# Second attention and first third of the experts' stage in another order; small splits handed between VectorE, ScalarE and GpSimd

## The chip, the cores and the metric

The kernel runs as one program on the eight cores of one Trainium2 chip. Each core has its own 4 of the 32 sequences; weights are the same on all, and nothing is exchanged. The metric is the device time in microseconds (us) of the slowest core: a median of 212.32 us over three runs (228.7, 210.72 and 212.32). One more execution was profiled.

## The reference

Four layers on x of shape 32 x 128 x 128 in float32, with a context of 32 x 77 x 96. Cut to what is computed:

```python
x = x + xattn0(layernorm(x), ctx)      # 16 heads of 64; softmax(q k^T / 8) v, then @ Wo + bo
x = x + moe0(layernorm(x))             # 16 experts, top 4 of 2 groups, squared relu, plus a shared expert
x = x + xattn1(layernorm(x), ctx)      # as the first, with other weights
x = x + ffn1(layernorm(x))
# ffn1(y): q, k, v = y @ Wq + bq, y @ Wk + bk, y @ Wv + bv     (one head of 128)
#          y = y + softmax(q k^T / sqrt(128)) v @ Wo + bo
#          gates = softmax(y @ Wg + bg)                        (8 experts, all of them used)
#          return y + sum_e gates[e] * (relu(y @ W1[e] + b1[e]) @ W2[e] + b2[e])
```

## The kernel before, in words

Every engine runs a list of instructions that is written out by hand. Engines meet through semaphores alone, so an instruction that waits holds up all that stands behind it on its engine.

A product of float32 matrices is made of three products: both operands are split into a high part (rounded to fp32r, an operand form of TensorE) and a low part (the rest), and high*high, high*low and low*high are added in PSUM (`split3`, L75 to L80). So nearly every operand needs a rounding copy ("hi") and a subtraction ("lo"): `kp` are keys with the query weights folded in, `f_w` the experts' weights, `f_hh` and `f_hl` the two parts of the hidden activations, `xh` and `xl` those of the transposed tokens, `f_qk` Wq and Wk of the last layer.

**Second attention** (`L` = 1). Eight items j, one for each sequence and half of the heads, go through a pipeline of slots k (`slot` on each engine). In slot k VectorE does `sums` of item k-1 (row sums of the exponentials and their reciprocal, L1495, L1497), `maxima` of item k (L1482) and `below_maxima` (L1489); ScalarE copies the transposed weights of item k-2 from PSUM (`x_pT`, L1132), rounds one piece of experts' weights (`w_hi`, L1098), copies the attended values (`x_oT`, L1137), then does the exponentials of item k (L1126); GpSimd multiplies by the reciprocal (`normed`, L1931) and makes the low part of a weight piece (`w_lo`, L1924); TensorE transposes the weights of item k-2 (L517), makes the scores of item k (L78 to L80), and the attended values of item k-2 (L535). In slots 5, 6 and 9 it projects (L565). `x1_fill` (PE, DVE) and `x1_before`, `x1_after` (ACT) put further work into the slots: keys of a head pair, values, tokens, and for the last layer the transposes of small weights (`f_rows`, `f_wv`, `f_bv`, L825 to L827) with their copies to SBUF (`f_cols`, `f_wvT`, `f_vo`) and the split of Wq and Wk (`f1_small_split`, L1704).

**Experts' stage** (`f1`). 32 steps s: `f1_up(s)` on TensorE, a relu on ScalarE, the high part (ScalarE for even s, VectorE for odd), the low part (`f1_lo`, L1796, VectorE), and `f1_down(s)`, which stands three steps later in TensorE's list. The first 16 steps take half of the tokens at a time. Woven into the first third is the one-head attention of the second pair of sequences (`f1_tokens_T(1)`, `f1_qk(1)`, `f1_v(1)`, `f1_scores(1)`, ... `f1_hidden_T(1)`, `f1_logits(1)`); steps from 8 on use the result. GpSimd makes low parts of weight pieces 8 to 15 and adds the scaled outputs of the experts up (`f_acc`, L2018). Piece 10 and 11 are those that the steps 4 to 7 need. `residual` adds the layer's residual into x, which the last addition reads.

SyncE issues the loads; the 13 small ones of the last layer (L385) stand after the second piece of its weights.

Of the kernel before, what the change touches and what calls it, by code (L numbers as in the profile page):

```python
# [63 lines left out]
RING1, LAG1 = 4, 3  # L64

# [92 lines left out]
def network(nc, a, out):  # L158
    with ExitStack() as ctx:
# [128 lines left out]
        M = sems("f1_", "t_psum t_sb small_hi small_lo xnT_psum xT_sb xT_hi xT_lo xnb qk_psum qk_sb v_psum v_sb "  # L288
# [14 lines left out]
        def w_unit(n):  # L303
# [9 lines left out]
                  {(1, True): 6, (1, False): 7})  # L313

        def values_bank(L, n):
            if n < (2, 6)[L]:
                return (6, 7)[n] if L == 0 else (5, 6, 0, 1, 2, 3)[n]
            return 7 if n % 2 else 5
# [76 lines left out]
        def _(pe):  # L395
# [124 lines left out]
            def attended(L, j):  # L520
# [65 lines left out]
            def values_of(L, k, ahead):  # L586
# [6 lines left out]
                elif L == 1:  # L593
                    pe.wait_ge(X[1]["xnT_lo"], NPAIR)
                else:
                    pe.wait_ge(X[0]["v_sb"], n - 1)
# [10 lines left out]
            def bank5_filled(L, k):  # L607
# [5 lines left out]
                return X[1]["v_sb"], 7 if k == 1 else 0  # L613
# [190 lines left out]
            def x1_fill(k, ahead):  # L804
# [3 lines left out]
                values_of(1, k, ahead)  # L808
# [36 lines left out]
            def f1_qk(pr):  # L845
# [3 lines left out]
                if pr == 0:  # L849
                    pe.wait_ge(M["small_hi"], 1)  # L850
                    pe.wait_ge(M["small_lo"], 1)
# [90 lines left out]
            def f1_bias2():  # L942
# [3 lines left out]
                pe.wait_ge(M["small_lo"], 2)  # L946
# [144 lines left out]
        def _(act):  # L1091
# [237 lines left out]
            def f1_gates_T(pr):  # L1329
                act.wait_ge(M["gT_psum"], pr + 1)  # L1330
                act.wait_ge(M["small_hi"], 5)
# [30 lines left out]
            def f1():  # L1362
                f1_relu(0)
                f1_tokens(1)
                f1_hi(0)
                f1_tokens_sb(1)
                f1_relu(1)
# [6 lines left out]
                f1_exps(1)  # L1374
                f1_relu(4)
# [4 lines left out]
                w_hi(11)  # L1380
                f1_relu(6)
                f1_hidden(1)
# [15 lines left out]
                for s in range(11, CI):  # L1398
                    if s > 11:
                        f1_relu(s)  # L1400
                    if s % 2 == 0:
# [41 lines left out]
        def _(dve):  # L1443
# [65 lines left out]
            def slot(L, k, fill):  # L1509
                if k == 1:  # L1510

                    maxima(L, k)
                if (L, k) == (0, 1):
# [6 lines left out]
                elif k < ITEMS:  # L1520
                    if k != 1:
                        maxima(L, k)
# [196 lines left out]
            def f1_bias2_rows():  # L1719
                dve.wait_ge(M["small_hi"], 5)  # L1720
                V.tensor_copy(b2_h[0:E1], b21[:]).then_inc(M["small_hi"], 1)
                V.tensor_copy(b2_h[LOW:], b21[:]).then_inc(M["small_hi"], 1)
                dve.wait_ge(M["small_hi"], 7)
# [65 lines left out]
            def f1_lo(s):  # L1789
                b = s % RING1  # L1790
                need(dve, M["down"], s + 1 - RING1)
                if s % 2 == 1:
                    dve.wait_ge(M["relu"], s + 1)
                    V.tensor_copy(hh1[:, b], h1[:, b]).then_inc(M["hi_dve"], 1)
                dve.wait_ge(M["hi_dve"] if s % 2 else M["hi_act"], s // 2 + 1)
                V.tensor_tensor(hl1[:, b], h1[:, b], hh1[:, b].bitcast(F32), ALU.subtract).then_inc(M["h_lo"], 1)  # L1796

            def x1_fill(k, ahead):
                if ahead:
                    if k == 0:  # L1800
                        tokens_lo(1, 1)
                        keys_lo(1, 7, KEYS1_BANK[7])
# [5 lines left out]
                if k == 3:  # L1808
                    f1_small_split()
# [13 lines left out]
            def f1():  # L1823
# [5 lines left out]
                f1_bias2_rows()  # L1829
                f1_lo(0)  # L1830
                f1_values(1)
                f1_gates(0)
# [3 lines left out]
                f1_gates_lo(0)  # L1836
                f1_softmax(1)
                f1_lo(3)
                f1_lo(4)
                f1_hidden(1)  # L1840
                f1_lo(5)
                f1_hidden_lo(1)
                f1_lo(6)
# [43 lines left out]
            f0()  # L1887
            keys_lo(1, 4, KEYS1_BANK[4])
            normalise(2, 0)
            keys_lo(1, 5, KEYS1_BANK[5])  # L1890
            tokens_lo(1, 0)
            normalise(2, 1)
            keys_lo(1, 6, KEYS1_BANK[6])
# [7 lines left out]
        def _(pool):  # L1901
# [80 lines left out]
            for k in range(1, ITEMS + 1):  # L1982
# [5 lines left out]
                w_lo(k - 1)  # L1988

# [6 lines left out]
            def residual(pr):  # L1996
                pool.wait_ge(M["x2"], pr + 1)
                xg = by_batch(xb(PAIR * pr, PAIR), PAIR)
                G.tensor_tensor(xg, xg, xn[:, PAIR * pr:PAIR * (pr + 1)], ALU.add).then_inc(M["res"], 1)

# [6 lines left out]
            w_lo(10)  # L2007
            residual(0)
# [51 lines left out]
```

## Time and profile before

| what | value |
|---|---|
| median of three runs | 212.32 us |
| the profiled execution's own time | 212.46 us |
| its span on the slowest core (core 0) | 210.7 us; the other cores 207.7 to 209.3 |
| granted TensorE clock | 1.00 of full speed on every core (0.999 on one) |
| busy: PE, DVE, ACT, POOL | 195.1, 159.7, 133.2, 82.2 us |
| second attention | 104 to 139 us of the span |
| experts' stage | 148 to 208 us |

Times in the text are microseconds from the start of the span. A busy time of PE is modelled and takes in the matmul's way through the array, so a PE that reads busy may still have room: what it can do shows in how close the starts of its instructions stand. The page's chain of work that ended last says which engine's work was last at each point; the waits say who kept whom.

### The profile page before, as it was taken

What the parts mean: (1) busy time and instruction counts of PE and PEld (TensorE: products, weight loads), DVE (VectorE), ACT (ScalarE), POOL (GpSimd) and SP (SyncE); (2) the same over time, 40 slices, a digit from 0 to 9 for tenths busy, and PEclk for the clock granted to TensorE, in tenths of its full rate; (3) what the DMA queues carried; (4) which work ended last, traced back from release to release, by engine and by line L of the source; (5) the groups of instructions that cost most, each with busy time, mean ns of one, the idle gap of its engine ahead of it and who ended that gap; (6) DMA issues with size and microseconds to landing.
All of it is one profiled execution on the core that took longest, in us unless ns stands there. A gap on an engine that the chain in (4) does not pass through costs nothing.

```text
span 210.7 us, 3934 instructions; the slowest of 8 cores (207.7 to 210.7 us)
## 1 busy us (share of the span) xinstructions
PE 195.1 (93%) x1396; PEld 161.0 (76%) x1396; DVE 159.7 (76%) x330; ACT 133.2 (63%) x259; POOL 82.2 (39%) x100
## 2 busy tenths in 40 slices
PE   6998989999999998999879899999898899999994
PEld 1676966789988885667757779789797899778884
DVE  0167978777884898895996965854789798999873
ACT  2157846565661589664568775574687699867840
POOL 0010555244240012670618585574308119943200
PEclk9999999999999999999999999999999999999999
DMA  5998670000041000000233330312200000000001
GB/s 70 242 252 174 202 187 3 2 0 5 0 149 53 0 3 0 0 2 0 64 97 80 103 99 0 104 55 72 74 0 2 3 0 0 3 0 2 0 0 50
DMA packets 15417, 11.33 MB, mean 54 GB/s; under 512 B 3573, under 2 KB 13359, under 8 KB 15399
## 3 DMA queue, kind: packets, MB, share of 16 engines
q1 hardware_dynamic: 15399, 11.10, 20.4%
q8 instruction: 11, 0.18, 0.3%
q14 instruction: 7, 0.06, 0.1%
HBM read 10.83 MB, written 0.26 MB: 53 GB/s over the span
## 4 chain that ended last, share of the span: by engine, by line
PE 58%; DVE 23%; ACT 9%; issue 5%; POOL 2%; DMA 2%; SPq 0%; ACTq 0%; DVEq 0%
PE banks L78 10%; PE banks L79 8%; PE banks L80 8%; PE banks L565 7%; PE banks L535 6%; PE banks L517 4%; DVE f_hl L1796 4%; DVE x_mx L1482 3%; DVE x_prob L1489 3%; DVE kp_l L1543 2%; ACT f_h L1343 2%; DMA raw<-in_L_xattn_Wk 2%; DVE x_rs L1495 2%; PE banks L461 2%; PE banks L436 2%
## 5 line engine op out<-in xcount | busy, mean ns | idle before, releaser
L1796 DVE TENSOR_TENSOR f_hl<-f_h,f_hh 128x512 fp32r<-128x512 f32 x32 | 31.4, 993 | 3.2 <-ACT f_hh L1350 2.6
L1931 POOL TENSOR_TENSOR x_prob<-x_prob,x_ri 128x308 f32<-128x308 f32 x32 | 21.8, 701 | 27.6 <-DVE x_ri L1497 27.5
L1343 ACT ACTIVATE f_h<-banks,f_cols 128x256 f32<-128x256 f32 (+1 forms) x48 | 24.5, 547 | 8.7 <-PE banks L80 8.5
L1924 POOL TENSOR_TENSOR f_w_l<-raw,f_w_h 128x512 fp32r<-128x512 f32 x16 | 21.4, 1336 | 11.7 <-ACT f_w_h L1098 11.1
L78 PE MATMUL banks<-f_hh,f_w_h 128*128 128x256 f32 (+1 forms) x58 | 20.4, 351 | 1.6 <-DVE f_hl L1796 1.0
L1132 ACT COPY x_pT<-banks 77x512 f32<-77x512 f32 x32 | 17.0, 584 | 7.1 <-PE banks L517 6.9
L78 PE MATMUL banks<-xh,f_w_h 128*128 128x256 f32 (+1 forms) x58 | 20.1, 346 | 0.6 <-ACT f_h L1207 0.4
L535 PE MATMUL banks<-x_pT,v 77*64 77x128 f32 x256 | 17.5, 279 | 2.1 <-ACT x_pT L1132 2.1
L79 PE MATMUL banks<-xl,f_w_h 128*128 128x256 f32 (+1 forms) x58 | 19.3, 333 | 0.0
L79 PE MATMUL banks<-f_hl,f_w_h 128*128 128x256 f32 (+1 forms) x58 | 19.3, 333 | 0.0
L80 PE MATMUL banks<-f_hh,f_w_l 128*128 128x256 f32 (+1 forms) x58 | 19.2, 331 | 0.0
L80 PE MATMUL banks<-xh,f_w_l 128*128 128x256 f32 (+1 forms) x58 | 19.2, 331 | 0.0
L517 PE MATMUL banks<-ident,x_prob 128*77 128x128 f32 x128 | 17.6, 276 | 1.1 <-POOL x_prob L1931 1.1
L2018 POOL TENSOR_TENSOR f_acc<-f_acc,f_part 128x256 f32<-128x256 f32 (+1 forms) x10 | 10.6, 1056 | 19.3 <-DVE f_part L1787 10.2
L535 PEld LDWEIGHTS banks<-x_pT,v 77*64 77x64 f32 x256 | 13.6, 136 | 5.8 <-ACT x_pT L1132 3.6
L517 PEld LDWEIGHTS banks<-ident,x_prob 128*77 128x77 f32 x128 | 14.4, 147 | 3.7 <-POOL x_prob L1931 2.8
L565 PE MATMUL banks<-wo,x_oT 128*128 128x128 f32 x128 | 16.5, 280 | 0.0
L1482 DVE TENSOR_REDUCE x_mx<-banks 128x8 f32<-128x616 f32 x16 | 12.5, 781 | 4.5 <-PE banks L80 4.5
L565 PEld LDWEIGHTS banks<-wo,x_oT 128*128 128x128 f32 x128 | 15.1, 192 | 1.0 <-issue 1.0
L78 PEld LDWEIGHTS banks<-f_hh,f_w_h 128*128 128x128 f32 x58 | 10.9, 188 | 6.0 <-DVE f_hl L1796 2.9
L1495 DVE TENSOR_REDUCE x_rs<-x_prob 128x8 f32<-128x616 f32 x16 | 12.6, 784 | 2.7 <-ACT x_prob L1126 2.6
L1117 ACT CAST kp_h<-banks 128x616 fp32r<-128x616 f32 x16 | 10.9, 679 | 5.5 <-PE banks L80 5.4
(244 smaller groups left out, 502.3 us busy)
## 6 DMA issues: line engine op xcount, KB each, us to landing
raw<-in_L_ffn_W SPq DMA_DIRECT2D x8, 512.0 KB, 3.8
wo<-in_L_xattn_Wo SPq DMA_DIRECT2D x2, 512.0 KB, 6.9
raw<-in_L_xattn_Wv SPq DMA_DIRECT2D x2, 384.0 KB, 6.8
raw<-in_L_xattn_Wq SPq DMA_DIRECT2D x2, 256.0 KB, 6.7
f_h<-in_L_ffn_up_w SPq DMA_DIRECT2D x1, 512.0 KB, 8.9
f_h<-in_L_ffn_down_w SPq DMA_DIRECT2D x1, 512.0 KB, 5.5
raw<-in_L_xattn_Wq SPq DMA_DIRECT2D x1, 512.0 KB, 6.7
raw<-in_L_xattn_Wk SPq DMA_DIRECT2D x2, 192.0 KB, 6.2
```

Of the source, the lines that this page charges most:

```text
L78: pe.matmul(out, a_hi, b_hi, start=first, stop=False)
L79: pe.matmul(out, a_hi, b_lo, start=False, stop=False)
L80: return pe.matmul(out, a_lo, b_hi, start=False, stop=last)
L517: last = T.transpose(bank(4 + odd, NK, P, m * P), prob[:, j % 3, HALF * odd + m], ident[:])
L535: last = T.matmul(ps[DH * odd:DH * (odd + 1), at:at + P], v[:, b, h * DH:(h + 1) * DH], pT[:, j % 2, HALF * odd + m], start=True, stop=True)
L565: last = T.matmul(bank(WO_BANK[b], P, P), oT[:, c, b % PAIR], wo[L][:, c * P:(c + 1) * P], start=c == 0, stop=c == NCH - 1)
L1132: S_.copy(pT[:, j % 2, HALF * odd:HALF * (odd + 1)].rearrange("k m t -> k (m t)"), bank(4 + odd, NK, BANK)).then_inc(X[L]["t_sb"], 1)
L1343: last = S_.activation(h1[:, s % RING1, hs], bank(s % 2, P, hs.stop - hs.start, hs.start), ACT.Relu, bias=cols[:, c:c + 1])
L1482: x_steps[L].link(V.tensor_reduce(mx[:, j % 2].rearrange("p (o m) -> p o m", o=2), sim_ps(j), AX_X, ALU.max))
L1796: V.tensor_tensor(hl1[:, b], h1[:, b], hh1[:, b].bitcast(F32), ALU.subtract).then_inc(M["h_lo"], 1)
L1924: G.tensor_tensor(lo[0:rows, ws], raw[0:rows, s, piece * BANK:(piece + 1) * BANK], hi[0:rows, ws].bitcast(F32), ALU.subtract).then_inc(RAW ...
L1931: G.tensor_tensor(prob[:, j % 3, hs], prob[:, j % 3, hs], ri[:, j % 2, hs].unsqueeze(2).broadcast_to([P, HALF, NK]), ALU.mult).then_inc(X[ ...
```

## The change

- **Way into the second attention.** VectorE normalises the tokens before the keys' low part of pair 4; the keys' low parts 6 and 7 and the tokens' low part of the second pair of sequences move behind `below_maxima` of item 0 and `sums` of item 0. ScalarE copies keys 7 and values 6 after the exponentials of item 0, values 7 in slot 3. TensorE makes values 6 in slot 0 and in another bank, values 7 in slot 2.
- **Small copies.** `f1_small_split` is gone from VectorE's slot 3. ScalarE rounds `f_qk_h` in slot 3, GpSimd subtracts `f_qk_l` (slot 5) and writes the zeros of `f_b_h` and `f_b_l` (slot 6). The copies `f_cols`, `f_wvT` and `f_vo` now stand behind those of the transposed attention weights, one slot later by name.
- **First third of the experts' stage.** TensorE transposes the second pair's tokens after `f1_up(1)`; VectorE's split of b2 and its gates' low part stand later; step 3's high part goes from VectorE to ScalarE; ScalarE copies the second pair's hidden tokens before `f1_relu(6)`. The low parts of weight pieces 10 and 11 go from GpSimd to VectorE, and so do both residual additions, which VectorE does after steps 18 and 22.

```diff
+RESIDUAL_AT = (18, 22)
+def hi_on_act(s):
+    return s % 2 == 0 or s == 3
 # PE
             def attended(L, j):
+                    if L == 1:
+                        pe.wait_ge(S["v_sb"], ITEMS - 1)
             def x1_fill(k, ahead):
                 if k == 0 and ahead:
                     tokens_T(1, 1)
                     keys_behind(7)
-                values_of(1, k, ahead)
+                    pe.wait_ge(X[1]["xnT_lo"], 1)
+                    values(1, 6, values_bank(1, 6))
+                if k == 2 and ahead:
+                    pe.wait_ge(X[1]["xnT_lo"], NPAIR)
+                    values(1, 7, values_bank(1, 7))
             def f1():
                 f1_up(0)
-                f1_tokens_T(1)
                 f1_logits(0)
                 f1_up(1)
+                f1_tokens_T(1)
 # ACT
             def x1_before(k):
                 if k == 0:
                     tokens_hi(1, 1)
-                    keys(1, 7, KEYS1_BANK[7])
                     act.wait_ge(F["x_upd"], NPAIR)
-                if k < ITEMS - 1:
-                    w_hi(k)
-                if (k, True) in VALUES[1]:
-                    values(1, VALUES[1][k, True], 5)
-            def x1_after(k):
-                if (k, False) in VALUES[1]:
-                    values(1, VALUES[1][k, False], 7)
                 if k == 3:
+                    values(1, 7, values_bank(1, 7))
+                    act.wait_ge(LD["small1"], 16 * len(f1_small))
+                    S_.copy(qk_h[:], qk1[:]).then_inc(M["qk_hi"], 1)
+                if k == 4:
                     act.wait_ge(M["t_psum"], 1)
                     S_.copy(cols[:], bank(7, P, CI + 2)).then_inc(M["t_sb"], 1)
                     S_.copy(wvT1[:], bank(7, P, 2 * P, P)).then_inc(M["t_sb"], 1)
-                if k == 4:
+                if k == 5:
                     act.wait_ge(M["t_psum"], 2)
                     S_.copy(vo1[:], bank(7, P, 2 * P)).then_inc(M["t_sb"], 1)
+                if k < ITEMS - 1:
+                    w_hi(k)
+            def x1_after(k):
+                if k == 0:
+                    keys(1, 7, KEYS1_BANK[7])
+                    values(1, 6, values_bank(1, 6))
 # DVE
+                if (L, k) == (1, 1):
+                    keys_lo(1, 7, KEYS1_BANK[7])
+                    tokens_lo(1, 1)
+                if k < ITEMS and (L, k) != (0, 1):
+                    maxima(L, k)
                     below_maxima(L, k)
-            def f1_small_split():
-                dve.wait_ge(LD["small1"], 16 * len(f1_small))
-                V.tensor_copy(qk_h[:], qk1[:]).then_inc(M["small_hi"], 1)
-                dve.wait_ge(M["small_hi"], 1)
-                V.tensor_tensor(qk_l[:], qk1[:], qk_h[:].bitcast(F32), ALU.subtract).then_inc(M["small_lo"], 1)
-                V.tensor_scalar(b2_h[:], sel_raw[:, 0:P], 0.0, None, ALU.mult).then_inc(M["small_hi"], 1)
-                V.tensor_scalar(b2_l[:], sel_raw[:, 0:P], 0.0, None, ALU.mult).then_inc(M["small_hi"], 1)
+            def w_lo(piece):
+                s, _, split, hi, lo, at = w_unit(piece // 2)
+                k = piece % 2
+                dve.wait_ge(RAW[s]["hi"], split + k + 1)
+                ws = slice(at + k * BANK, at + (k + 1) * BANK)
+                V.tensor_tensor(lo[:, ws], raw[:, s, k * BANK:(k + 1) * BANK], hi[:, ws].bitcast(F32), ALU.subtract).then_inc(RAW[s]["lo"], 1)
+            def f1_residual(pr):
+                dve.wait_ge(M["x2"], pr + 1)
+                xg = by_batch(xb(PAIR * pr, PAIR), PAIR)
+                V.tensor_tensor(xg, xg, xn[:, PAIR * pr:PAIR * (pr + 1)], ALU.add).then_inc(M["res"], 1)
             def f1():
+                    if s in RESIDUAL_AT:
+                        f1_residual(RESIDUAL_AT.index(s))
 # POOL
                 w_lo(k - 1)
+                if k == 6:
+                    for t in (b2_h, b2_l):
+                        G.tensor_tensor(t[:], sel_raw[:, 0:P], sel_raw[:, 0:P], ALU.subtract).then_inc(M["by_pool"], 1)
+                if k == 5:
+                    pool.wait_ge(M["qk_hi"], 1)
+                    G.tensor_tensor(qk_l[:], qk1[:], qk_h[:].bitcast(F32), ALU.subtract).then_inc(M["by_pool"], 1)
             with_bias(1)
-            w_lo(10)
-            residual(0)
-            w_lo(11)
-            residual(1)
```

VectorE's rows in slots 0 and 1 of the second attention, before (`kp_l` is a keys' low part, `xl` the tokens' low part, `x_mx` the maxima, `x_prob` the subtraction of the maxima, `x_rs` and `x_ri` the sums and reciprocals):

```order
L1543 TENSOR_TENSOR kp_l<-banks,kp_h 128x2x4x77
L1482 TENSOR_REDUCE x_mx<-banks 128x8
L1489 TENSOR_TENSOR x_prob<-banks,x_mx 128x616
L1467 TENSOR_TENSOR xl<-banks,xh 128x256
L1543 TENSOR_TENSOR kp_l<-banks,kp_h 128x2x4x77
L1482 TENSOR_REDUCE x_mx<-banks 128x8
L1495 TENSOR_REDUCE x_rs<-x_prob 128x8
L1497 RECIPROCAL x_ri<-x_rs 128x8
L1489 TENSOR_TENSOR x_prob<-banks,x_mx 128x616
```

and now:

```order
L1502 TENSOR_REDUCE x_mx<-banks 128x8
L1509 TENSOR_TENSOR x_prob<-banks,x_mx 128x616
L1563 TENSOR_TENSOR kp_l<-banks,kp_h 128x2x4x77
L1515 TENSOR_REDUCE x_rs<-x_prob 128x8
L1517 RECIPROCAL x_ri<-x_rs 128x8
L1563 TENSOR_TENSOR kp_l<-banks,kp_h 128x2x4x77
L1487 TENSOR_TENSOR xl<-banks,xh 128x256
L1502 TENSOR_REDUCE x_mx<-banks 128x8
L1509 TENSOR_TENSOR x_prob<-banks,x_mx 128x616
```

Both keys' parts stand one place later each, and the sums of item 0 come before the maxima of item 1.

ScalarE's rows of slot 3 to the start of slot 5, before:

```order
L1132 COPY x_pT<-banks 77x512 x2
L1098 CAST f_w_h<-raw 128x512
L1137 COPY x_oT<-banks 128x4x128
L1126 ACTIVATE x_prob<-x_prob 128x616
L1276 COPY f_cols<-banks 128x34
L1277 COPY f_wvT<-banks 128x256
L1132 COPY x_pT<-banks 77x512 x2
L1098 CAST f_w_h<-raw 128x512
L1137 COPY x_oT<-banks 128x4x128
L1126 ACTIVATE x_prob<-x_prob 128x616
L1280 COPY f_vo<-banks 128x256
L1132 COPY x_pT<-banks 77x512 x2
```

and now:

```order
L1149 COPY x_pT<-banks 77x512 x2
L1139 COPY v<-banks 77x512
L1285 CAST f_qk_h<-f_qk 128x256
L1115 CAST f_w_h<-raw 128x512
L1154 COPY x_oT<-banks 128x4x128
L1143 ACTIVATE x_prob<-x_prob 128x616
L1149 COPY x_pT<-banks 77x512 x2
L1288 COPY f_cols<-banks 128x34
L1289 COPY f_wvT<-banks 128x256
L1115 CAST f_w_h<-raw 128x512
L1154 COPY x_oT<-banks 128x4x128
L1143 ACTIVATE x_prob<-x_prob 128x616
```

The small copies stood between the exponentials and the next `x_pT`; they now stand behind `x_pT`, ahead of the exponentials, and two more copies have come into slot 3.

VectorE's rows in the first third of the experts' stage, from the end of the attention's softmax (`f_att`) to the hidden tokens' low part (`xl`), before:

```order
L1748 TENSOR_TENSOR f_att<-f_att,f_sinv 128x256
L1794 CAST f_hh<-f_h 128x512
L1796 TENSOR_TENSOR f_hl<-f_h,f_hh 128x512 x2
L1754 TENSOR_TENSOR xn<-xn,banks 128x256
L1794 CAST f_hh<-f_h 128x512
L1796 TENSOR_TENSOR f_hl<-f_h,f_hh 128x512
L1759 TENSOR_TENSOR xl<-banks,xh 128x256
```

and now:

```order
L1771 TENSOR_TENSOR f_att<-f_att,f_sinv 128x256
L1819 TENSOR_TENSOR f_hl<-f_h,f_hh 128x512
L1803 TENSOR_TENSOR f_gT<-banks,f_gT 8x256
L1729 TENSOR_TENSOR f_w_l<-raw,f_w_h 128x512
L1819 TENSOR_TENSOR f_hl<-f_h,f_hh 128x512
L1777 TENSOR_TENSOR xn<-xn,banks 128x256
L1817 CAST f_hh<-f_h 128x512
L1819 TENSOR_TENSOR f_hl<-f_h,f_hh 128x512
L1782 TENSOR_TENSOR xl<-banks,xh 128x256
```

One rounding has left the stretch, the gates' low part (`f_gT`) and a weight piece's low part (`f_w_l`) have come into it.

## Rows read from the trace of the kernel before

**Rows 1.** The page: span, and the chain that ended last by engine.

```profile
span 210.7 us, 3934 instructions; the slowest of 8 cores (207.7 to 210.7 us)
PE 58%; DVE 23%; ACT 9%; issue 5%; POOL 2%; DMA 2%; SPq 0%; ACTq 0%; DVEq 0%
```

**Rows 2.** Chain of waits, 97 to 150 us: start, us, what.

```profile
112.77 0.81 DVE x_mx L1482
...
117.72 1.33 DVE f_qk_h L1707
...
122.86 0.35 ACT f_vo L1280
123.22 0.97 ACT x_pT L1132 x2
...
124.23 1.09 PE banks L535 x16
```

**Rows 3.** Timeline, slots 2 and 3: start, us, engine, line, operation, releaser.

```profile
111.18 0.80 DVE L1495 TENSOR_REDUCE x_rs<-x_prob 128x8 f32<-128x616 f32 x1 [0.78 <-ACT x_prob L1126]
...
115.06 1.05 ACT L1132 COPY x_pT<-banks 77x512 f32<-77x512 f32 x2
115.19 0.80 DVE L1495 TENSOR_REDUCE x_rs<-x_prob 128x8 f32<-128x616 f32 x1 [0.78 <-ACT x_prob L1126]
116.00 0.62 ACT L1098 CAST f_w_h<-raw 128x512 fp32r<-128x512 f32 x1
116.14 0.75 DVE L1482 TENSOR_REDUCE x_mx<-banks 128x8 f32<-128x616 f32 x1
117.30 0.59 ACT L1137 COPY x_oT<-banks 128x512 f32<-128x512 f32 x1 [0.68 <-PE banks L535]
117.61 1.28 POOL L1924 TENSOR_TENSOR f_w_l<-raw,f_w_h 128x512 fp32r<-128x512 f32 x1
117.63 1.40 DVE L1707 CAST f_qk_h<-f_qk 128x256 fp32r<-128x256 f32 x1
117.78 0.72 ACT L1126 ACTIVATE x_prob<-x_prob 128x616 f32<-128x616 f32 x1
119.69 0.78 DVE L1495 TENSOR_REDUCE x_rs<-x_prob 128x8 f32<-128x616 f32 x1
```

**Rows 4.** Waits of PE, 149 to 172 us: total, times, longest.

```profile
PE banks L900 <- ACT xT L1322: 1.1, 1, 1.1
PE banks L78 <- DVE f_hl L1796: 0.6, 1, 0.6
PE banks L842 <- DVE xn L1462: 0.6, 1, 0.6
```

**Rows 5.** Timeline, experts' stage: start, us, engine, line, operation, releaser.

```profile
154.46 0.69 DVE L1796 TENSOR_TENSOR f_hl<-f_h,f_hh 128x512 fp32r<-128x512 f32 x1
158.47 2.40 DVE L1796 TENSOR_TENSOR f_hl<-f_h,f_hh 128x512 fp32r<-128x512 f32 x2
159.02 1.31 POOL L1924 TENSOR_TENSOR f_w_l<-raw,f_w_h 128x512 fp32r<-128x512 f32 x1 [8.10 <-ACT f_w_h L1098]
161.13 0.63 DVE L1794 CAST f_hh<-f_h 128x512 fp32r<-128x512 f32 x1
161.79 1.68 DVE L1796 TENSOR_TENSOR f_hl<-f_h,f_hh 128x512 fp32r<-128x512 f32 x1
164.26 0.61 PE L900 MATMUL banks<-f_wg,xT 128*128 128x8 f32 x4 [1.13 <-ACT xT L1322]
186.99 0.69 DVE L1796 TENSOR_TENSOR f_hl<-f_h,f_hh 128x512 fp32r<-128x512 f32 x1
```

**Rows 6.** Chain of waits, 186 to 192 us: start, us, what.

```profile
184.91 1.12 DVE f_hl L1796
...
186.07 0.50 PE banks L78
186.57 0.23 PE banks L79
```

More of the change, by code:

```diff
@@ L127, in f1_step, with rounded @@
     return [(C1 * e + 2 * (i % 2) + j, ts, slice(j * PW, (j + 1) * PW), ys, i % 2 == j == 0, i % 2 == j == 1) for j in range(2)]
+def hi_on_act(s):
+    return s % 2 == 0 or s == 3
+def rounded(s):
+    return sum(hi_on_act(n) == hi_on_act(s) for n in range(s + 1))
 def f0_low_on_dve(i):
@@ L312, in network @@
         VALUES = ({(2, True): 2, (2, False): 3, (3, True): 4, (3, False): 5, (4, True): 6, (4, False): 7},
-                  {(1, True): 6, (1, False): 7})
+                  {})
         def values_bank(L, n):
@@ L317, in values_bank @@
                 return (6, 7)[n] if L == 0 else (5, 6, 0, 1, 2, 3)[n]
+            if L == 1:
+                return n
             return 7 if n % 2 else 5
@@ L528, in attended @@
                     pe.wait_ge(S["xnT_lo"], 1)
+                    if L == 1:
+                        pe.wait_ge(S["v_sb"], ITEMS - 1)
                 else:
@@ L612, in bank5_filled @@
                     return F["wt_lo"], WT_AHEAD.get(k, -1) + 1
-                return X[1]["v_sb"], 7 if k == 1 else 0
+                return X[1]["v_sb"], 0
             def f0_weights_T(q):
@@ L849, in f1_qk @@
                 if pr == 0:
-                    pe.wait_ge(M["small_hi"], 1)
-                    pe.wait_ge(M["small_lo"], 1)
+                    pe.wait_ge(M["qk_hi"], 1)
+                    pe.wait_ge(M["by_pool"], 1)
                     pe.wait_ge(X[1]["sub"], ITEMS - 1)
@@ L945, in f1_bias2 @@
                 pe.wait_ge(M["gT_lo"], NPAIR)
-                pe.wait_ge(M["small_lo"], 2)
+                pe.wait_ge(M["small_lo"], 1)
                 pe.wait_ge(M["gb_sb"], LEAD // 2)
@@ L1365, in f1 @@
                 f1_hi(0)
+                f1_relu(1)
                 f1_tokens_sb(1)
-                f1_relu(1)
                 f1_gate_exps(0)
@@ L1374, in f1 @@
                 f1_exps(1)
+                f1_hi(3)
                 f1_relu(4)
@@ L1380, in f1 @@
                 w_hi(11)
+                f1_hidden(1)
                 f1_relu(6)
-                f1_hidden(1)
                 f1_hi(6)
@@ L1400, in f1 @@
                         f1_relu(s)
-                    if s % 2 == 0:
+                    if hi_on_act(s):
                         f1_hi(s)
@@ L1509, in slot @@
             def slot(L, k, fill):
-                if k == 1:
+                if (L, k) == (0, 1):
                     maxima(L, k)
-                if (L, k) == (0, 1):
                     below_maxima(L, k)
@@ L1791, in f1_lo @@
                 need(dve, M["down"], s + 1 - RING1)
-                if s % 2 == 1:
+                if not hi_on_act(s):
                     dve.wait_ge(M["relu"], s + 1)
                     V.tensor_copy(hh1[:, b], h1[:, b]).then_inc(M["hi_dve"], 1)
-                dve.wait_ge(M["hi_dve"] if s % 2 else M["hi_act"], s // 2 + 1)
+                dve.wait_ge(M["hi_act"] if hi_on_act(s) else M["hi_dve"], rounded(s))
                 V.tensor_tensor(hl1[:, b], h1[:, b], hh1[:, b].bitcast(F32), ALU.subtract).then_inc(M["h_lo"], 1)
@@ L1800, in x1_fill @@
                     if k == 0:
-                        tokens_lo(1, 1)
-                        keys_lo(1, 7, KEYS1_BANK[7])
+                        keys_lo(1, 6, KEYS1_BANK[6])
                     if k == 7:
@@ L1807, in x1_fill @@
                     return
-                if k == 3:
-                    f1_small_split()
                 if k == 6:
@@ L1828, in f1 @@
                 f1_tokens_lo(1)
-                f1_bias2_rows()
                 f1_lo(0)
                 f1_values(1)
+                f1_bias2_rows()
                 f1_gates(0)
@@ L1835, in f1 @@
                 f1_lo(2)
-                f1_gates_lo(0)
                 f1_softmax(1)
                 f1_lo(3)
+                f1_gates_lo(0)
+                w_lo(10)
                 f1_lo(4)
@@ L1842, in f1 @@
                 f1_hidden_lo(1)
+                w_lo(11)
                 f1_lo(6)
@@ L1887, in _ @@
             f0()
+            normalise(2, 0)
             keys_lo(1, 4, KEYS1_BANK[4])
-            normalise(2, 0)
-            keys_lo(1, 5, KEYS1_BANK[5])
             tokens_lo(1, 0)
             normalise(2, 1)
-            keys_lo(1, 6, KEYS1_BANK[6])
+            keys_lo(1, 5, KEYS1_BANK[5])
             for k in range(ITEMS + 1):
@@ L1994, in with_bias @@
                 G.tensor_tensor(xn[:, bs], xn[:, bs], bo1[:].unsqueeze(1).broadcast_to([P, PAIR, P]), ALU.add).then_inc(M["xnb"], 1)
[L1996 to L1999, printed above, removed]
             with_bias(0)
```

13 lines of the change are left out of this document (4 added, 9 removed).

## The prediction, made before the changed kernel ran

> **What bounds the kernel now.** I read the page first. Its chain of work that ended last is 58% TensorE and 23% VectorE [rows 1], so what a freed engine is worth has to be read stretch by stretch: a microsecond counts only where the work that ended last is the work that the change takes away. Next I read the chain of waits over the second attention. The reader is to see there that three of its links are not attention at all: the maxima of item 2 start at 112.77, late, behind TensorE's work on item 0, which waits for GpSimd; VectorE's rounding of Wq and Wk stands in the chain at 117.72; ScalarE's copy `f_vo` at 122.86 stands ahead of the `x_pT` copies for which TensorE's attended values of item 3 wait until 124.23 [rows 2]. From 124.23 to the end of the item's projection TensorE follows on without a gap, so the time at which that row starts is the gauge for the whole attention: what is won up to there moves everything behind it, and what is won on another engine without moving it is lost.
>
> Then the timeline of slots 2 and 3, for what a link costs beyond what would have stood there anyway [rows 3]; then TensorE's waits in the experts' stage, which are only three, 1.1, 0.6 and 0.6 us [rows 4]; then the timeline there, where low parts that take 0.69 alone take far longer beside GpSimd [rows 5]; and last the chain from 186 us, where TensorE takes over for good at 186.07 [rows 6].
>
> **The change part by part.**
>
> *Way into the second attention.* VectorE's sums of item 1 start at 111.18 [rows 3], and one slot later the way from the start of the sums to the maxima is 0.95 (115.19 to 116.14, rows 3). So the maxima of item 2 could have started at 112.13; they started at 112.77 [rows 2], since the scores of item 2 stand in TensorE's list behind the transposes of item 0, and these wait for GpSimd's product of item 0. In the new order VectorE sums item 0 right after its exponentials; two things that stood before it (maxima of item 1, one keys' part) stand behind it. So GpSimd starts well over 0.64 earlier, and TensorE too. But VectorE does the same pieces of work between the start of item 0 and the start of item 2, so it gets to the maxima of item 2 no sooner than its own list lets it. I count the wait, 0.64, less 0.1 for the two parts that now come after the sums: 0.55. Lower bound 0.3, if ScalarE's keys 7 and values 6, now behind the exponentials of item 0, keep VectorE waiting. Upper bound the whole 0.64.
>
> *The split of Wq and Wk leaves VectorE.* The chain shows 1.33 and three smaller rows there, but that isn't what it costs: the exponentials of item 3 ended at 117.78 + 0.72 = 118.50, and VectorE could not have gone on before 118.53. It went on at 119.69 [rows 3]. The gain is 1.16. Of the 1.40 of the rounding most is a wait: it ends at 119.03, just behind GpSimd's row of 117.61 + 1.28 = 118.89.
>
> *`f_vo` behind `x_pT`.* 0.35 off the chain [rows 2].
>
> These three make 0.55 + 1.16 + 0.35 = 2.06. What goes back: ScalarE now has a values copy (as large as an `x_oT`, 0.59) and the rounding of `f_qk` (half a weight piece: 0.31 from 0.62) in slot 3, ahead of the exponentials. Its own list is 1.05 + 0.62 + 0.59 + 0.72 = 2.98 there [rows 3], the slot of VectorE 118.53 - 115.19 = 3.34: 0.36 free, 0.90 added. But the rows overlap (the weight piece starts 0.94 behind an `x_pT` pair of 1.05), about 0.1 for each of six, so it just about fits; `f_cols` and `f_wvT`, which stood behind the exponentials, come ahead of them in slot 4. I take 0.3 back, between 0 and 0.54 + 0.35 = 0.9. **Second attention: 1.75 gained**, between 0.55 + 1.16 - 0.9 + 0.35 = 1.2 and 2.1. What GpSimd gets (`f_qk_l`, two writes of zeros) I cost at nothing: it waited for VectorE's reciprocals ahead of every product, and its low parts there are needed by the last layer only, 15 us later. If that cover failed, the product of item 5 or 6 would be late by at most half a weight piece, 0.64 [from 1.28, rows 3]. The small loads on SyncE are issued as before; ScalarE now waits for them where VectorE did; were they late, all that stands behind on ScalarE would be.
>
> *First third of the experts' stage.* Beside GpSimd's low part at 159.02 and what follows it there, VectorE's two low parts take 2.40 instead of 2 x 0.69, and the next 1.68 instead of 0.69 [rows 5]: 1.02 + 0.99 = 2.01 too much. All four GpSimd rows leave this stretch, so VectorE gets 2.01 back, and a rounding (0.63 at 161.13). It takes on two weight pieces, of the shape of a low part: 2 x 0.69 = 1.38. Net 2.01 + 0.63 - 1.38 = 1.26 less. But what TensorE waits for, 1.1 ahead of the logits at 164.26, is ScalarE's copy of the hidden tokens [rows 4, 5], and ScalarE gets that rounding, 0.62 [as in rows 3], ahead of it. The two stand in series: 1.26 - 0.62 = 0.64 by this count. Moving the tokens' transposes behind `f_up(1)` fills TensorE's wait of 0.6 [rows 4], but makes the second pair's tokens, its queries and its values later by about the length of the step that went ahead, so nothing is left of it. And the split of b2 now stands ahead of the gates, no longer in a wait of VectorE: 0.3 lost. **0.3 gained** is my number; at best all three waits go, 1.1 + 0.6 + 0.6 = 2.3; at worst ScalarE is last throughout, and its added 0.62 is lost.
>
> *Residuals on VectorE* behind steps 18 and 22: free, as long as step 19's low part, which ended at 186.99 + 0.69 = 187.68 [rows 5], ends before its matmuls. These follow step 17's by 0.96 and three triples of 0.70 (three rows of 0.23, rows 6): 186.07 + 3.06 = 189.13. The slack is 1.45, a residual at most 0.69.
>
> **The sum.** 1.75 + 0.3 = 2.05 off the profiled execution's 212.46 (span 210.7 and 1.76 around it): **210.4 us**. That execution lies 0.14 above the median of 212.32; the other undisturbed run shown is 210.72.
>
> **The rule that bears on it.** The rows show a lock rather than a sharing: the rounding of 256 columns took 1.40, beside GpSimd, and ended 0.14 behind it; a rounding twice as large took 0.63 [rows 3, 5]. The Trainium skill says so (SBUF — State Buffer, section "SBUF: two separate sides"): of VectorE with two SBUF inputs, or in a mode with two ports, and GpSimd, the first to start holds the shared ports for the whole instruction and the other is blocked; the trace agrees. The same rule speaks against the change: low parts and residuals on VectorE have two SBUF inputs, so each of them in turn shuts GpSimd out, and waits for it. That is the third rival.
>
> **Rivals.**
> - *All of TensorE's waits go.* VectorE's 2 us back lets the second pair's attention end early enough that the 1.1 vanishes. For it: VectorE's rows from 153 to 163 stand end to end. Against it: the awaited row is ScalarE's, which gets more to do. 212.46 - 1.75 - 2.3 = 208.4. Chance 0.17.
> - *ScalarE becomes the bound.* Its added copies in slots 3 and 4 delay the exponentials, and its extra rounding the hidden tokens: -1.2 and +0.6, 211.9. For it: 0.90 added to 0.36 free [rows 3]. Against: overlap of its rows. Chance 0.17.
> - *Slower: the residuals meet GpSimd's accumulations.* These run on behind step 16, and a residual that waits for one takes up to 0.69 + 0.99 = 1.68 (as the blocked low part, rows 5); its successor, if blocked in turn, 0.99 more. VectorE released TensorE last at 186.07, so it has only the slack of 1.45. From 1.45 us of delay on TensorE pays: twice 2.67 - 1.45 = 1.2, that is 2.4, and if ScalarE gives back the attention too (1.2 of gain, 0.6 of loss), 212.46 - 0.6 + 2.4 = 214.3. Chance 0.06.
> - *The change doesn't move the gauge*: what keeps TensorE's row from starting before 124.23 is something that the chain doesn't name, such as TensorE's own list. 212.4, chance 0.05.
>
> The forecast has 0.55.
>
> **How the numbers follow.** The bounds of the costs give 212.46 - 2.1 - 2.3 = 208.1 to 212.46 - 1.2 + 0.6 = 211.9; the runs of one kernel lie 1.7 us apart (210.72 to 212.46), so I add 0.3 below and 0.5 above: 207.8 to 212.4. The rival that is slower, and about 0.1 of the other cases, lie outside. A change that a measurement of this kernel can tell from none is about 2%, 4.25 us: faster means under 208.1, slower over 216.6. Under 208.1 lies just under half of the first rival and a little of the forecast, 0.11; over 216.6 only an unforeseen stall, 0.03; within 2%: 0.86.
>
> **What would show it.** In the chain of the changed kernel no `f_qk_h` and no `f_vo`; the first L535 row of item 3 (TensorE) at about 122.5 instead of 124.23; the exponentials of item 3 no later than 0.1 behind their subtraction (else ScalarE is the bound). In the experts' stage low parts of 0.69 between 156 and 163, TensorE's wait for the hidden tokens still there, near 1 us; at 184 to 188 no wait of TensorE for `f_hl` beyond today's. The prediction is wrong if the L535 row hasn't moved by 1 us at least, if the wait ahead of L900 is gone, or if the residuals stand in the chain.

## The result, and the profile after

The changed kernel takes 209.26 us (median of 10 runs, 208.81 to 209.96); the kernel before, on the same chip, 212.28 (three of its ten runs lie at 229 and are left out of the ratio). The ratio is 0.9899, with a 95% interval of 0.9871 to 0.9926: 1.0% faster, clear of the noise. The forecast was 210.4, so the time lies in the range, and within 2%; but one of its two gains turned out to be a loss.

What the cores do before the second attention, which the change leaves as it was, ends up to 3 us apart between cores and runs, so times are compared from a mark on the same core: the start of the first experts' output transposes (L740 before, L753 after). From there three stretches follow on, and their sum; each is the same on the four cores read (0, 1, 4 and 5) within 0.1 us in nearly all runs. They are the instrument for all that follows, in us (medians of the four cores):

| kernel | mark to item 3's attended values | from there to the second gate logits | from there to the output sums | mark to output sums |
|---|---|---|---|---|
| before | 25.68 | 40.03 | 40.02 | 105.72 |
| changed | 23.80 | 40.24 | 40.04 | 104.08 |

The attention gained 1.88 (forecast 1.75), the first third of the experts' stage lost 0.21 (forecast: 0.3 gained), and the rest stayed. The 1.64 in all lies within the ratio's interval (209.26 / 0.9899 = 211.4, and of that 0.74% to 1.29%: 1.6 to 2.7 us).

The page of the changed kernel: span, and the chain that ended last, by engine.

```profile
span 207.7 us, 3932 instructions; the slowest of 8 cores (206.3 to 207.7 us)
PE 60%; DVE 16%; ACT 13%; issue 4%; DMA 3%; POOL 1%; SPq 0%; ACTq 0%; DVEq 0%
```

Against [rows 1], VectorE's share of the chain fell from 23% to 16%, and ScalarE's rose from 9% to 13%. Where that happened the chain shows. All rows of the changed kernel and of the experiments below are those of core 5. Second attention of the changed kernel, slots 3 to 5 (start, us, what; its L1149 is L1132 of before, its L550 is L535):

```profile
115.02 0.80 DVE L1509 TENSOR_TENSOR x_prob<-banks,x_mx 128x616 f32<-128x616 f32 x1
115.89 0.73 ACT L1143 ACTIVATE x_prob<-x_prob 128x616 f32<-128x616 f32 x1
116.65 0.80 DVE L1515 TENSOR_REDUCE x_rs<-x_prob 128x8 f32<-128x616 f32 x1 [0.83 <-ACT x_prob L1143]
119.96 1.05 ACT L1149 COPY x_pT<-banks 77x512 f32<-77x512 f32 x2
120.91 0.37 ACT L1292 COPY f_vo<-banks 128x256 f32<-128x256 f32 x1
```

```profile
117.63 1.09 PE banks L550 x16
118.72 0.42 PE banks L836 x2
119.14 0.22 PE banks L837 x2
119.36 0.87 PE banks L530 x8
...
121.08 1.07 PE banks L550 x16
```

The first fence is the timeline, the second the chain. No `f_qk_h` stands between subtraction and sums, `f_vo` stands behind the `x_pT` pair, and the exponentials of item 3 start 0.07 behind the end of their subtraction (115.02 + 0.80). From 117.63 to 128.91 the chain is TensorE alone: what bounded this part in [rows 2] is gone.

TensorE's waits in the experts' stage, 144 to 172 us of the changed kernel, and the chain there:

```profile
PE banks L904 <- ACT f_attT L1331: 0.7, 1, 0.7
PE banks L917 <- ACT xT L1341: 0.7, 1, 0.7
PE banks L79 <- DVE f_hl L1819: 0.7, 1, 0.7
PE banks L79 <- issue: 0.3, 1, 0.3
```

```profile
150.03 0.42 DVE f_v L1756
150.45 0.12 DVE f_b_h L1744
150.57 0.03 issue
150.60 0.23 DVE f_b_h L1745
...
150.85 0.28 DVE f_b_l L1747
151.13 0.09 DVE f_gsum L1796
...
153.84 0.60 ACT f_hh L1369
...
159.50 0.86 ACT f_h L1362 x2
...
160.90 0.38 ACT xT L1341
```

Set against [rows 4], the sum of the waits is the same: 2.4 after, 2.3 before. Three links in the chain come from the change: the split of b2 (0.68 from 150.45 to 151.13), ScalarE's rounding of step 3 (153.84), and its relu of step 6 (159.50), now between the two copies of the hidden tokens; the second copy (`xT`, 160.90) is the one that the logits wait for (L917, before L900). Which of them cost time the chain can't say.

### The profile page after: what moved, and what is told of

Read it like the earlier page. It is cut to its first block, busy times and chain, and to the rows that moved or that the text cites. A ratio compares the mean times of both kernels' runs of the same rounds, so it can differ in the third digit from the quotient of the medians.

```text
span 207.7 us, 3932 instructions; the slowest of 8 cores (206.3 to 207.7 us)
## 1 busy us (share of the span) xinstructions
PE 193.8 (93%) x1396; PEld 159.8 (77%) x1396; DVE 157.1 (76%) x329; ACT 133.7 (64%) x261; POOL 78.9 (38%) x99
## 4 chain that ended last, share of the span: by engine, by line
PE 60%; DVE 16%; ACT 13%; issue 4%; DMA 3%; POOL 1%; SPq 0%; ACTq 0%; DVEq 0%
PE banks L79 10%; PE banks L80 8%; PE banks L81 8%; PE banks L550 8%; PE banks L580 7%; PE banks L530 5%; ACT f_h L1362 3%; DMA raw<-in_L_xattn_Wq 3%; DVE f_hl L1819 2%; DVE kp_l L1563 2%; DVE x_prob L1509 2%; ACT x_pT L1149 2%; DVE x_mx L1502 2%; PE banks L474 2%; PE banks L641 1%
## 5 line engine op out<-in xcount | busy, mean ns | idle before, releaser
L1819 DVE TENSOR_TENSOR f_hl<-f_h,f_hh 128x512 fp32r<-128x512 f32 x32 | 28.2, 890 | 3.2 <-ACT f_hh L1369 2.6
L1149 ACT COPY x_pT<-banks 77x512 f32<-77x512 f32 x32 | 17.0, 582 | 7.0 <-PE banks L530 6.8
L1947 POOL TENSOR_TENSOR f_w_l<-raw,f_w_h 128x512 fp32r<-128x512 f32 x14 | 18.6, 1327 | 3.7 <-ACT f_w_h L1115 3.0
L550 PE MATMUL banks<-x_pT,v 77*64 77x128 f32 x256 | 17.5, 279 | 1.6 <-ACT x_pT L1149 1.6
L550 PEld LDWEIGHTS banks<-x_pT,v 77*64 77x64 f32 x256 | 13.6, 136 | 5.6 <-ACT x_pT L1149 3.4
L1143 ACT ACTIVATE x_prob<-x_prob 128x616 f32<-128x616 f32 x16 | 11.5, 719 | 4.7 <-DVE x_prob L1509 4.6
```

The source lines that it names most:

```text
L550: last = T.matmul(ps[DH * odd:DH * (odd + 1), at:at + P], v[:, b, h * DH:(h + 1) * DH], pT[:, j % 2, HALF * odd + m], start=True, stop=True)
L1149: S_.copy(pT[:, j % 2, HALF * odd:HALF * (odd + 1)].rearrange("k m t -> k (m t)"), bank(4 + odd, NK, BANK)).then_inc(X[L]["t_sb"], 1)
L1947: G.tensor_tensor(lo[0:rows, ws], raw[0:rows, s, piece * BANK:(piece + 1) * BANK], hi[0:rows, ws].bitcast(F32), ALU.subtract).then_inc(RAW ...
```

## The experiments

**The two halves.** `att_only` has the attention of the changed kernel and the experts' stage of before; `f1_only` the reverse (the edits are those of the diff, by stage).

att_only: 

> The second attention as in the changed kernel (way in, split of Wq and Wk, small copies), the experts' stage as in the kernel before. Gauges within one core: from the mark (TensorE's transposes of the first expert layer's output, just ahead of the second attention) to the attended values of item 3, 25.67 before and 23.81 in the changed kernel; from there to the second pair's gate logits, 40.03 and 40.25; from there to the output sums, 40.06 and 40.0. Theory (attention is the whole gain, the experts' first third loses 0.2): 23.8, 40.03, 40.06, so 0.2 less than the changed kernel and 1.9 less than before; time about 0.990 of before or a little less. Rival (the new order of the experts' stage is needed to keep the gain, since an earlier start shifts GpSimd's low parts into VectorE's work): 23.8, then over 40.6; time over 0.993 of before.

f1_only: 

> The second attention as in the kernel before, the experts' stage as in the changed kernel. Theory: mark to item 3 25.67, then 40.25 (0.2 longer than before), then 40.0; time 1.000 to 1.002 of before. Rival (the freed lock pays, and the loss seen is due to the earlier arrival): under 39.8 in the middle gauge, time 0.998 or less.

| kernel | median, ratio to before (95%) | mark to item 3 | to logits | mark to output sums |
|---|---|---|---|---|
| `att_only` | 209.69, 0.9929 (0.9901 to 0.9956) | 23.80 | 40.00 | 103.83 |
| `f1_only` | 211.62, 1.0026 (1.0004 to 1.0048) | 25.68 | 40.23 | 105.91 |

The halves add up: -1.9 and +0.2. The second half alone makes the kernel slower, if by little. So the whole gain is the attention's. The ratios to before can't order `att_only` (0.9929) and the changed kernel (0.9899): they were taken against different runs of the kernel before, and their intervals overlap. The stretches within a core can.

**The attention, step by step.** `way_only` has just the new way in; `way_split` has also the split of Wq and Wk off VectorE, with the three small copies left where they were.

```diff
 # way_only -> way_split, ScalarE, slot 3; VectorE's f1_small_split goes,
 # its subtraction and its zeros go to GpSimd (slots 5 and 6)
+    act.wait_ge(LD["small1"], 16 * len(f1_small))
+    S_.copy(qk_h[:], qk1[:]).then_inc(M["qk_hi"], 1)
 # way_split -> att_only, ScalarE: from behind the exponentials to behind x_pT
-x1_after(3): f_cols, f_wvT     x1_after(4): f_vo
+x1_before(4): f_cols, f_wvT    x1_before(5): f_vo
```

way_only: 

> Only the new way into the second attention: split of Wq and Wk on VectorE in slot 3, small copies where they were, experts' stage as before. Theory (way in is worth about 0.45 to 0.55 and the split 1.16): mark to the attended values of item 0 13.65 against 14.10, to item 3 25.1 to 25.2 against 25.67. Rival (the way in is worth nothing by itself, since VectorE and GpSimd lose it in slot 3): 25.6 or more.

way_split: 

> Attention with the new way in and with the split of Wq and Wk off VectorE, but with the copies f_cols, f_wvT and f_vo back behind the exponentials, ahead of the next x_pT; experts' stage as before. Theory (f_vo was worth the 0.35 that the chain showed): mark to item 3 24.1 to 24.2. Rival (TensorE's own list limits it now, so the copies are free): 23.8. Rival (ScalarE is the bound with the split on it): over 24.5.

Measured from the mark to item 3: 25.68 before, 25.08 with the way in (0.60), 24.34 with the split too (0.74), 23.80 with the small copies (0.54). The 24.34 fits none of the three expectations for `way_split`; it lies between the first and the third. In `way_split`, VectorE's sums of slot 4 start 19.39 behind the mark instead of 20.53, 1.14 sooner; but the exponentials one slot later only 0.73 sooner. Its chain (start, us, what) says who took the rest:

```profile
113.17 0.48 ACT v L1139
113.66 0.30 ACT f_qk_h L1285
113.96 0.52 ACT f_w_h L1115
114.48 0.45 ACT x_oT L1154
...
115.47 0.19 ACT f_cols L1295
115.66 0.28 ACT f_wvT L1296
115.93 0.97 ACT x_pT L1149 x2
```

ScalarE now is the last: the values' copy and the rounding that the change put there, then the two small copies ahead of `x_pT`. With these moved behind `x_pT` the third step brings 0.54, more than the 0.35 of `f_vo`, since two more copies leave the path. The attended values of item 2 show their share: `f_cols` and `f_wvT` stand ahead of them in `way_split`, `f_vo` only behind them, and they start 20.72 behind the mark there and 20.36 in `att_only`, 0.36 sooner. So `f_vo` can have added no more than 0.18; no run moved it alone.

**What the first third lost.** Two theories on its 0.21. A: b2's three small rows on VectorE hold up the gates, the second pair's softmax and all behind it (`b2_ahead` puts them into the wait ahead of the values; before the change they stood one row earlier, ahead of step 0's low part). B: ScalarE's longer list does. Each experiment here is the changed kernel with one step moved.

```diff
 # b2_ahead: VectorE
+    f1_bias2_rows()
     f1_values(1)
-    f1_bias2_rows()
 # sb_first: ScalarE
     f1_hidden(1)
+    f1_hidden_sb(1)
     f1_relu(6)
     f1_hi(6)
-    f1_hidden_sb(1)
 # b2_sb: both
```

b2_ahead: 

> The changed kernel with one step moved: the split of b2's rows on VectorE stands ahead of the second pair's values instead of behind them, in a wait of VectorE of 1.08 us. Gauges of the changed kernel (start of item 3's attended values to the second gate logits 40.24, first output transpose to output sum 104.08). Theory A (the three small rows, 0.7 with their gaps, delay the gates, the second pair's maxima, exponentials and everything to the logits): 39.5 to 39.7, total 103.4 to 103.6. Theory B (ScalarE's list, with step 3's rounding and with the hidden tokens' copy behind step 6's relu and rounding, is last): 40.1 to 40.25, total 104.0 to 104.1.

sb_first: 

> The changed kernel with one step moved on ScalarE: the second copy of the second pair's hidden tokens ahead of step 6's relu and rounding. Theory B (these two rows stand between the tokens' low part, ended at 160.09, and the copy at 160.90): item 3 to logits 39.5 to 39.6, and total 103.4 if nothing else takes over. Theory A (b2's rows on VectorE have made the whole way late): 40.0 to 40.2, total 103.9 to 104.1. A rival for the total alone: the later relu and rounding hold TensorE behind the logits; then the part from the logits to the output sum grows from 40.04 by as much as the first part shrinks.

b2_sb: 

> The changed kernel with both moves: b2's rows ahead of the values, and the hidden tokens' second copy ahead of step 6's relu and rounding. If both hold the chain in series (A and B): 38.8 to 39.0 from item 3 to the logits, total 102.7 to 102.9. If only one of them does: no better than the better of the two alone, 39.5, total 103.4. TensorE has 2.3 us of waits there, so less than 37.9 is excluded.

| kernel | item 3 to logits | from there to output sums | mark to output sums |
|---|---|---|---|
| changed | 40.24 | 40.04 | 104.08 |
| `b2_ahead` | 39.57 | 40.03 | 103.40 |
| `sb_first` | 39.46 | 40.29 | 103.55 |
| `b2_sb` | 38.79 | 40.27 | 102.86 |

Both hold, in series: 0.67 and 0.78 to the logits add up to 1.45. `sb_first` gives 0.25 back behind the logits, as the rival for the total said in kind, if not in full. The timeline of VectorE in `b2_ahead` shows where the rows went:

```profile
148.41 0.21 DVE L1744 CAST f_b_h<-f_b 8x128 fp32r<-8x128 f32 x1
148.65 0.22 DVE L1745 CAST f_b_h<-f_b 8x128 fp32r<-8x128 f32 x1
148.91 0.28 DVE L1747 TENSOR_TENSOR f_b_l<-f_b,f_b_h 8x128 fp32r<-8x128 f32 x1
149.58 0.42 DVE L1756 TENSOR_TENSOR f_v<-banks,f_vo 128x256 f32<-128x256 f32 x1 [0.39 <-PE banks L883]
```

They lie in VectorE's wait for the second pair's values, and 0.39 of it is left.

**One edit undone at a time.** `lows_back` gives the weight pieces 10 and 11 and the residuals to GpSimd again; `hi3_back` the rounding of step 3 to VectorE; `tokens_back` puts the second pair's transposes behind step 0 again; `swap_back` puts ScalarE's relu of step 6 ahead of `f1_hidden(1)` again. All else is the changed kernel.

```diff
 # lows_back: VectorE
-    w_lo(10), w_lo(11)
-    f1_residual(0), f1_residual(1)
 # lows_back: GpSimd
+    w_lo(10); residual(0)
+    w_lo(11); residual(1)
 # hi3_back: ScalarE (VectorE then does the rounding)
-    f1_hi(3)
 # tokens_back: TensorE
     f1_up(0)
+    f1_tokens_T(1)
     f1_logits(0); f1_up(1)
-    f1_tokens_T(1)
 # tokens_back: ScalarE, their second copy
+    f1_tokens_sb(1)
     f1_relu(1)
-    f1_tokens_sb(1)
 # swap_back: ScalarE
+    f1_relu(6)
     f1_hidden(1)
-    f1_relu(6)
```

lows_back: 

> The changed kernel, but GpSimd computes the low parts 10 and 11 and the two residuals again, as in the kernel before; the order of the change stays. If the work beside GpSimd's rows is what VectorE lost time to (low parts of 1.4 to 1.7 instead of 0.69) and VectorE is in the chain: item 3 to logits 40.7 to 41.5, since two blocked low parts cost 2.0 more and the two weight pieces 1.38 less, at the place where the chain runs over VectorE. If ScalarE alone sets the end there: 40.2 to 40.3, no change.

hi3_back: 

> The changed kernel with one edit undone: step 3's rounding is VectorE's again (0.35), not ScalarE's (0.6). If ScalarE's longer list is a part of the loss: the copy of the second pair's transposed weights 0.4 to 0.5 earlier, item 3 to the logits 39.7 to 39.9. If it is covered on ScalarE, or VectorE pays as much as ScalarE saves: 40.15 to 40.3.

tokens_back: 

> The changed kernel with one edit undone: the second pair's token transposes on TensorE stand behind step 0 again (and ScalarE's second copy of them ahead of step 1's relu). As the prediction has it, the move is worth nothing: 40.1 to 40.35 from item 3 to the logits. If earlier tokens make the values and all behind them earlier: 39.6 to 39.9. If TensorE's wait of 0.6 that the move fills comes back in full: 40.7 to 40.9.

swap_back: 

> The changed kernel with one edit undone: ScalarE's relu of step 6 stands ahead of the second pair's first copy of the hidden tokens again, so that only step 6's rounding, not relu and rounding, stands between that copy and the second one. If the relu's new place has eaten part of what VectorE gained: the copy for the logits 0.4 to 0.5 earlier, item 3 to the logits 39.7 to 39.85, total 103.6 to 103.7. If the later first copy makes VectorE's low part, and with it the second copy, as much later: 40.15 to 40.3, total 104.0 to 104.1.

| kernel | item 3 to logits | against the changed kernel's 40.24 |
|---|---|---|
| `lows_back` | 41.08 | +0.84 |
| `hi3_back` | 40.24 | 0.00 |
| `tokens_back` | 40.25 | +0.01 |
| `swap_back` | 39.94 | -0.30 |

`lows_back`, timeline of GpSimd, then of VectorE and of ScalarE:

```profile
156.51 1.42 POOL L1943 TENSOR_TENSOR f_w_l<-raw,f_w_h 128x512 fp32r<-128x512 f32 x1 [8.45 <-ACT f_w_h L1115]
157.88 0.73 POOL L2024 TENSOR_TENSOR x<-x,xn 128x256 f32<-128x256 f32 x1
158.56 1.31 POOL L1943 TENSOR_TENSOR f_w_l<-raw,f_w_h 128x512 fp32r<-128x512 f32 x1
159.83 0.93 POOL L2024 TENSOR_TENSOR x<-x,xn 128x256 f32<-128x256 f32 x1
```

```profile
156.09 0.69 DVE L1819 TENSOR_TENSOR f_hl<-f_h,f_hh 128x512 fp32r<-128x512 f32 x1
158.57 1.59 DVE L1817 CAST f_hh<-f_h 128x512 fp32r<-128x512 f32 x1
160.19 1.11 DVE L1819 TENSOR_TENSOR f_hl<-f_h,f_hh 128x512 fp32r<-128x512 f32 x1
161.22 0.41 DVE L1782 TENSOR_TENSOR xl<-banks,xh 128x256 fp32r<-128x256 f32 x1
161.67 0.37 ACT L1341 COPY xT<-banks 128x256 f32<-128x256 f32 x1 [0.71 <-DVE xl L1782]
```

Beside GpSimd the rounding takes 1.59 and the low part 1.11; in the changed kernel 0.42 and 0.69 (158.61 and 159.07). So VectorE's relief is real, and here the copy `xT` waits for VectorE. In the changed kernel it doesn't: VectorE's `xl` ends at 160.09 (159.67 + 0.42), and the copy starts at 160.90, behind ScalarE's own rows:

```profile
159.67 0.42 DVE L1782 TENSOR_TENSOR xl<-banks,xh 128x256 fp32r<-128x256 f32 x1
159.23 0.37 ACT L1336 CAST xh<-banks 128x256 fp32r<-128x256 f32 x1 [1.24 <-PE banks L910]
159.50 0.85 ACT L1362 ACTIVATE f_h<-banks,f_cols 128x256 f32<-128x256 f32 x2
160.38 0.62 ACT L1369 CAST f_hh<-f_h 128x512 fp32r<-128x512 f32 x1
160.90 0.37 ACT L1341 COPY xT<-banks 128x256 f32<-128x256 f32 x1
```

In the kernel before, the relu stood ahead of `xh`; with it back there (`swap_back`) 0.30 returns, somewhat less than the 0.4 to 0.5 expected. And `hi3_back` takes 0.60 out of the changed kernel's chain of waits and changes nothing: with the rounding gone, ScalarE waits 0.53 for TensorE at the next row, the relu:

```profile
154.40 0.84 ACT L1362 ACTIVATE f_h<-banks,f_cols 128x256 f32<-128x256 f32 x2 [0.53 <-PE banks L81]
```

Counted from item 3's attended values, this relu starts at 33.38, and at 33.40 in the changed kernel. VectorE's rounding, back there with 0.42, costs nothing either: the low part behind it starts 0.43 later than in the changed kernel, and waits that VectorE has there (0.39 and 0.47 in the changed kernel) take that up.

**A faster version.** `best` is `b2_sb` with one more move: ScalarE's copy `f_attT`, the 0.7 for which TensorE waits ahead of L904, stands ahead of the relu of step 5.

```diff
+    f1_weights_T(1)
     f1_relu(5)
-    f1_weights_T(1)
```

best: 

> The changed kernel with three steps moved: b2's rows ahead of the values, the hidden tokens' second copy ahead of step 6's relu and rounding, and on ScalarE the copy of the second pair's transposed weights ahead of step 5's relu (TensorE waits 0.75 for that copy, which stands 0.7 behind the relu's start). If the chain runs over that copy: item 3 to the logits 38.1 to 38.3 (with the first two moves alone 38.79), total 102.1 to 102.4, and a ratio to the kernel before of 0.979 to 0.984. If the copy's wait only moves to the tokens behind it (VectorE's low parts): 38.6 to 38.8, total 102.6 to 102.9, 0.982 to 0.986.

It takes 208.07 (median), 0.9845 of before (0.9811 to 0.9879), just over the 0.979 to 0.984 that was expected with a chain over that copy; item 3 to the logits is 38.23 and the mark to the output sums 102.30, 1.78 less than the changed kernel. Of TensorE's waits of 0.7 between 144 and 172 us none is left:

```profile
PE banks L965 <- issue: 0.3, 1, 0.3
PE banks L79 <- issue: 0.3, 1, 0.3
```

## Why the prediction was right, and where it was wrong

*Way into the second attention*: 0.55 forecast, 0.60 measured. Right in mechanism and size: VectorE's sums of item 1 start where they did (12.68 behind the mark in `way_only`, 12.63 before), those of item 2 0.61 sooner, so the gain is the wait between the two.

*The split off VectorE, less what ScalarE gives back*: 1.16 - 0.3 = 0.86 forecast, 0.74 measured. The first number was right to 0.02 where it was read (VectorE's sums 1.14 sooner); the second was short: the giving back is 1.14 - 0.73 = 0.41.

*Small copies behind `x_pT`*: 0.35 forecast, 0.54 measured. The term counted `f_vo` alone, which brought 0.18 at most. `f_cols` and `f_wvT` also leave the path to `x_pT`, 0.19 + 0.28 in the chain of `way_split`, and brought 0.36; the prediction had set them down as a burden on slot 4. The two slips nearly cancel: that the attention's 1.75 stands so close to 1.88 is in part luck.

*First third of the experts' stage*: 0.3 gained by forecast, 0.21 lost. **This is the step that failed**, by its terms:

| term | forecast | measured |
|---|---|---|
| VectorE's relief from GpSimd, less the pieces it takes on | 2.01 - 1.38 = 0.63 less (the 1.26 has the next line's 0.63 in it) | 0.84 less (`lows_back`) |
| rounding of step 3, from VectorE to ScalarE | 0.63 less and 0.62 more | 0.00 (`hi3_back`) |
| split of b2 ahead of the gates | 0.3 more | 0.67 more (`b2_ahead`) |
| tokens behind step 1 | 0 | 0.01 less (`tokens_back`) |
| relu of step 6 behind the first copy of the hidden tokens | not in the sum | 0.30 more (`swap_back`) |

The measured terms make 0.67 + 0.30 - 0.84 - 0.01 = 0.12 lost; 0.09 of the 0.21 isn't explained by single edits, which need not add up. No run put b2's rows back exactly where they stood, and none tried the new place of the gates' low part alone.

The forecast's error has two main parts, 0.37 and 0.30, of which the relief, 0.21 more than forecast, gave some back. The split of b2 was taken for a trifle, though three rows of 8 x 128, each started only when the one before has ended, take 0.68 of VectorE, and VectorE is in the chain there. And the swap of a relu and a copy on ScalarE was read over, although the prediction named the copy behind them as the one that TensorE awaits; it decides how much of VectorE's relief arrives: with that copy straight behind `xl` (`sb_first`) 0.78 more does. The rounding of step 3 came out right in the sum, but not in mechanism: it was counted in series on both engines, and neither side of it counts. ScalarE had a wait of 0.53 right behind it, which the kernel before shows too (its core 0):

```profile
156.93 0.84 ACT L1343 ACTIVATE f_h<-banks,f_cols 128x256 f32<-128x256 f32 x2 [0.53 <-PE banks L80]
```

So the rival in which ScalarE becomes the bound was right for the copies that TensorE waits for here, but not by the row it named; in the attention it was wrong, as the exponentials start 0.07 behind their subtraction. The rival in which all waits of TensorE go fails: they are 2.4. It takes the three moves of `best` to make those of 0.7 go. The rival in which the gauge doesn't move fails by its 1.88.

*The residuals*, on VectorE behind steps 18 and 22, cost nothing, as forecast: 40.04 behind the logits, against 40.02 before and 40.04 in `lows_back`, where GpSimd does them. VectorE's and GpSimd's rows there:

```profile
183.59 0.41 DVE L1734 TENSOR_TENSOR x<-x,xn 128x256 f32<-128x256 f32 x1
188.82 0.41 DVE L1734 TENSOR_TENSOR x<-x,xn 128x256 f32<-128x256 f32 x1
```

```profile
180.46 2.06 POOL L2038 TENSOR_TENSOR f_acc<-f_acc,f_part 128x256 f32<-128x256 f32 x2
185.75 2.00 POOL L2038 TENSOR_TENSOR f_acc<-f_acc,f_part 128x256 f32<-128x256 f32 x2 [3.23 <-DVE f_part L1810]
```

They fall between the accumulations, which end at 182.52 and 187.75, and take 0.41; TensorE has no wait from 183 to 200 us. The meeting that the slower rival feared does not take place.

Of the signs that the prediction named, all came but one: the attended values of item 3 start 1.88 sooner, neither `f_qk_h` nor `f_vo` stands in the chain, VectorE's low parts between 156 and 163 take 0.69, and no wait for `f_hl` was added behind 184 us. TensorE's wait for the hidden tokens is still there, but with 0.7 rather than near 1; another of 0.7 has come in ahead of L904.

## What to carry to other kernels

An engine that is relieved pays only as far as the instruction that the next engine awaits moves: follow that one instruction, and read each engine's order in front of it, swaps of two rows included. A row in the chain of waits isn't a price: ask for what its engine would wait next without it; here 0.60 in the chain was worth nothing, and a swap that adds no work 0.30. Small splits belong into a wait of the engine that does them, not into the row of work that a softmax hangs on.

## What the runs showed of the hardware

In `lows_back` a rounding of 128 x 512 on VectorE, 0.42 in the changed kernel without GpSimd beside it, took 1.59 beside GpSimd's low part, and ended (160.16) 0.3 behind it (159.87), as a row does that is held and not slowed. The low part after it, with two inputs in SBUF, took 1.11 instead of 0.69 and ended (161.30) 0.5 behind GpSimd's residual (160.76). The Trainium skill has it so (SBUF — State Buffer, section "SBUF: two separate sides"): of GpSimd and of VectorE with two SBUF inputs or in a two-port mode, the first to start holds the shared ports for the whole instruction. The trace agrees, with 1.59 and 1.11 where 0.42 and 0.69 stand without GpSimd. GpSimd pays as well: in `lows_back` its first residual, begun in a pause of VectorE (156.78 to 158.24), took 0.73; the second, which runs while VectorE's held rounding ends and its low part begins, 0.93.

Small rows cost more than their size suggests: 0.21 and 0.22 for roundings of 8 x 128 elements and 0.28 for their subtraction, against 0.42 and 0.69 for 128 x 512, four times the columns.
